# One context buffer refilled by halves, five row buffers, and another opening for a gated attention and mixture-of-experts kernel

## What was changed

The second context buffer goes; the one that is left is filled again by halves of its columns, each once four chunks that read it are done, and the chunks are put in the order of the halves. A fifth buffer for rows of x takes part of its room. In the opening, the small loads are issued by ScalarE's queue, the mask comes in two parts, the wait for all weights is split, PE runs 56 matmuls on a constant tile while it waits, ScalarE runs an Exp on that tile, the first sums and squares are put between the evictions of the projections, and DVE converts the masks behind the first mean. The first chunk of the second sequence moves from the opening into the loop, so that each chunk of a later sequence comes one tile later. In DVE's loop, one step of the positions moves from the end of an iteration to a place inside the next, behind its scaling of scores. The diff below is cut: places where only the index of a row buffer changes from 4 to NX are left out.

```diff
-        ctx_sb = [sb(f"ctx_sb{i}", [P, CC, S], F32, a_mem) for i in range(2)]
+        ctx_sb = sb("ctx_sb", [P, CC, S], F32, a_mem)
         qk = [sb(f"qk{i}", [P, 2, CC, S], F32, a_mem) for i in range(2)]
-        xb = [sb(f"xb{i}", [P, H], F32, a_mem) for i in range(4)]
+        xb = [sb(f"xb{i}", [P, H], F32, a_mem) for i in range(NX)]
         junk = [sb(f"junk{i}", [P, S], BF16, a_mem) for i in range(2)]
...
         scattered = sem("scattered")
 
         CONSTS = 9
+        WARM = 56
         PARTS = 4
-        WEIGHT_TILES = [g for g in range(3, N) if g not in (TB, TB + 1)][0:5 * PARTS]
+        WEIGHT_TILES = [g for g in range(3, N) if g % 4 != 1][0:5 * PARTS]
         SMALL = KH
...
         block = ctx.enter_context(nc.Block())
 
 
-        CHUNKS = [(1, 0, 0), (1, 0, 1), (1, 1, 0), (1, 1, 1), (0, 0, 0), (0, 1, 0), (0, 0, 1), (0, 1, 1)]
...
         def _(sp):
-            def load_ctx(b):
-                sp.dma_start(ctx_sb[b % 2][:], ctxT[b]).then_inc(ctx_loaded[b % 2], 16)
+            def load_ctx(b, n):
+                cols = slice(n * NH, (n + 1) * NH)
+                if b:
+                    sp.wait_ge(proj_done, 8 * b - 4 + 4 * n)
+                sp.dma_start(ctx_sb[:, :, cols], ctxT[b, :, :, cols]).then_inc(ctx_loaded[n], 16)
 
...
                 sp.dma_start(kpm_u8[:], kpm[b].partition_broadcast(P)).then_inc(kpm_loaded, 16)
 
             def load_x(g):
-                sp.dma_start(xb[g % 4][:], x[g * P:(g + 1) * P, :]).then_inc(x_loaded[g % 4], 16)
+                sp.dma_start(xb[g % NX][:], x[g * P:(g + 1) * P, :]).then_inc(x_loaded[g % NX], 16)
 
...
 
-            sp.dma_start(w_qk[:, 1], wkT).then_inc(w_loaded, 16)
-            sp.dma_start(b_qk[:, 1], bkT).then_inc(w_loaded, 16)
-            load_ctx(0)
-            sp.dma_start(w_qk[:, 0], wqT).then_inc(w_loaded, 16)
-            sp.dma_start(b_qk[:, 0], bqT).then_inc(w_loaded, 16)
+            def load_mask(js):
+                sp.dma_start(mask_u8[:, js], mask[js.start * P:js.stop * P].rearrange("(j p) s -> p j s", p=P)).then_inc(mask_loaded[js.start // 2], 16)
+
+            sp.dma_start(w_qk[:, 1], wkT).then_inc(wk_loaded, 16)
+            load_ctx(0, 0)
+            load_ctx(0, 1)
             load_x(0)
-            sp.dma_start(gates[:, 0:1], g_x.partition_broadcast(P)).then_inc(gates_loaded, 16)
-            sp.dma_start(gates[:, 1:2], g_f.partition_broadcast(P)).then_inc(gates_loaded, 16)
-            load_kpm(0)
-            sp.dma_start(mask_u8, mask.rearrange("(j p) s -> p j s", p=P)).then_inc(mask_loaded, 16)
+            load_mask(slice(0, 2))
             load_x(1)
+            load_mask(slice(2, TB))
             for k in range(KH):
                 r = slice(k % QS * 32, k % QS * 32 + 32)
                 sp.dma_start(gw_sb[r, k // QS::2], gwT[:, k].rearrange("(q i) e -> i q e", i=32)).then_inc(small_loaded, 16)
             load_x(2)
             load_x(3)
-            load_ctx(1)
+            load_x(4)
 
             sp.wait_ge(consts_made, CONSTS)
             for half in range(2):
                 r = slice(T + half * P, T + (half + 1) * P)
                 sp.dma_start(h_whole[r], hrow[3][:]).then_inc(rows_cleared, 16)
                 sp.dma_start(out[r, :].rearrange("t (q c) -> t q c", q=QS), hrow[3][:, :, 0:QH]).then_inc(rows_cleared, 16)
+            load_ctx(1, 0)
             for g in range(N):
                 b, j = g // TB, g % TB
-                if 1 <= g < N - 3:
-
-                    sp.wait_ge(x1_stored[(g - 1) % 4], 16 * ((g - 1) // 4 + 1))
+                if 1 <= g <= N - NX:
+
+                    sp.wait_ge(x1_stored[(g - 1) % NX], 16 * ((g - 1) // NX + 1))
                     sp.wait_ge(h_done, g)
-                    load_x(g + 3)
+                    load_x(g - 1 + NX)
                 sp.wait_ge(x1_ready, g + 1)
-                sp.dma_start(out[g * P:(g + 1) * P, :], xb[g % 4][:]).then_inc(x1_stored[g % 4], 16)
+                sp.dma_start(out[g * P:(g + 1) * P, :], xb[g % NX][:]).then_inc(x1_stored[g % NX], 16)
                 if g >= 3:
                     store_h(g - 3)
 
-                if j == 0 and b < B - 2:
-                    sp.wait_ge(proj_done, 8 * (b + 1))
-                    load_ctx(b + 2)
+                if j == 1 and b < B - 1:
+                    load_ctx(b + 1, 1)
+                if j == 5 and b < B - 2:
+                    load_ctx(b + 2, 0)
                 if j == 0 and b < B - 1:
                     sp.wait_ge(kpm_used, b + 1)
...
                 bank = ps_t[:, 0:NH // P].rearrange("p k t -> p (k t)") if b == 0 and i % 2 else ps_j[:]
-                pe.wait_ge(ctx_loaded[b % 2], 16 * (b // 2 + 1))
+                pe.wait_ge(ctx_loaded[n], 16 * (b + 1))
                 behind = 8 * b + i - (1 if b == 0 else 0)
                 if behind > 0:
                     pe.wait_ge(proj_out, behind)
                 for k in range(CC):
-                    mm = pe.matmul(bank, w_qk[:, which, k, o * P:(o + 1) * P], ctx_sb[b % 2][:, k, n * NH:(n + 1) * NH],
+                    mm = pe.matmul(bank, w_qk[:, which, k, o * P:(o + 1) * P], ctx_sb[:, k, n * NH:(n + 1) * NH],
                                    start=(k == 0), stop=(k == CC - 1))
                 mm.then_inc(proj_done, 1)
...
+                else:
+                    pe.wait_ge(proj_out, 8)
                 for k in range(KH):
                     mm = pe.transpose(ps_t[:, k, :], hrow[g % 4][:, k // 2, k % 2 * P:(k % 2 + 1) * P], ident[:])
...
 
-            pe.wait_ge(w_loaded, 16 * 4)
+            pe.wait_ge(consts_made, 1)
+            for _ in range(WARM):
+                pe.matmul(ps_w[:, 0], ones[:], ones[:], start=True, stop=True)
+            pe.wait_ge(wk_loaded, 16)
             for i in range(6):
+                if i == 2:
+                    pe.wait_ge(wq_loaded, 16)
                 project(0, i)
             scores(0)
             project(0, 6)
@@ -443,7 +460,6 @@
             project(0, 7)
             pe.wait_ge(small_loaded, 16 * SMALL)
             pe.wait_ge(consts_made, CONSTS)
-            project(1, 0)
             for g in range(N + 4):
                 if 2 <= g < N + 2:
                     positions(g - 2)
@@ -451,8 +467,8 @@
                     places(g - 4)
                 if 1 <= g <= N:
                     turn_h(g - 1)
-                if g + 1 + TB < N:
-                    project((g + 1) // TB + 1, (g + 1) % TB)
+                if g + TB < N:
+                    project(g // TB + 1, g % TB)
                 if 1 <= g <= N:
                     logits(g - 1)
...
         def _(s):
-            s.wait_ge(w_loaded, 16 * 4)
+            s.dma_start(b_qk[:, 1], bkT).then_inc(bias_loaded, 16)
+            s.dma_start(w_qk[:, 0], wqT).then_inc(wq_loaded, 16)
+            s.dma_start(b_qk[:, 0], bqT).then_inc(bias_loaded, 16)
+            s.dma_start(gates[:, 0:1], g_x.partition_broadcast(P)).then_inc(gates_loaded, 16)
+            s.dma_start(gates[:, 1:2], g_f.partition_broadcast(P)).then_inc(gates_loaded, 16)
+            s.dma_start(kpm_u8[:], kpm[0].partition_broadcast(P)).then_inc(kpm_loaded, 16)
+            s.wait_ge(consts_made, 1)
+            s.activation(junk[0][:, 0:P], ones[:], ACT.Exp).then_inc(table_ready, 1)
+            s.wait_ge(bias_loaded, 32)
 
             def project_out(b, i):
...
-                if g == 1:
-                    s.wait_ge(x_summed, g)
-                if g >= 2:
+                s.wait_ge(x_loaded[g % NX], 16 * (g // NX + 1))
+                if g:
                     s.wait_ge(x_squared, g)
-                s.activation(junk[0][:], xb[g % 4][:], ACT.Identity, accum_out=xsum[:, g % 4:g % 4 + 1]).then_inc(x_summed, 1)
+                s.activation(junk[0][:], xb[g % NX][:], ACT.Identity, accum_out=xsum[:, g % 4:g % 4 + 1]).then_inc(x_summed, 1)
 
             def x_square(g):
                 s.wait_ge(nmean_ready, g + 1)
-                s.wait_ge(x_summed, max(g + 1, 2))
+                s.wait_ge(x_summed, g + 1)
                 if g == 1:
                     s.wait_ge(x_squared, g)
-                s.activation(junk[0][:], xb[g % 4][:], ACT.Square, bias=nmean[:, g % 4:g % 4 + 1],
+                s.activation(junk[0][:], xb[g % NX][:], ACT.Square, bias=nmean[:, g % 4:g % 4 + 1],
...
                     s.dma_start(raw_d[:].rearrange("p m h -> p (m h)")[:, cs],
                                 wd[0].rearrange("p m h -> p (m h)")[:, cs]).then_inc(d_loaded, 16)
 
-            for i in range(6):
-                project_out(0, i)
+            s.wait_ge(table_ready, 1)
+            project_out(0, 0)
+            project_out(0, 1)
+            x_sum(0)
+            project_out(0, 2)
             s.wait_ge(gates_loaded, 32)
             s.activation(tanh_g[:], gates[:], ACT.Tanh).then_inc(tanh_ready, 1)
-            for g in range(2):
-                x_sum(g)
+            project_out(0, 3)
             x_square(0)
+            project_out(0, 4)
+            x_sum(1)
+            project_out(0, 5)
             x_square(1)
```

(78 more changed lines are left out.)

## The computation

```python
qp = jnp.einsum('bsh,oh->bso', q, Wq) + bq          # q = k = ctx_512 (4, 1024, 256)
kp = jnp.einsum('bth,oh->bto', k, Wk) + bk
scores = jnp.einsum('bsh,bth->bst', qp, kp) * scaling * qc_score     # qc_score = _layernorm(x)
scores = jnp.where(attn_mask[None] | key_padding_mask[:, None, :], -jnp.inf, scores)
x = x + jnp.tanh(g_xattn[0]) * jax.nn.softmax(scores, axis=-1)
# experts, on _layernorm(x)
probs = jax.nn.softmax(hidden @ gate_w.T)
w, sel = jax.lax.top_k(probs, K);  w = w / sum(w)
# the first CAP tokens of each expert, in order of tokens, are gathered to inp
h = jax.nn.silu(jnp.einsum('ech,ehi->eci', inp, wg)) * jnp.einsum('ech,ehi->eci', inp, wu)
out = jnp.einsum('eci,eih->ech', h, wd)
x = x + jnp.tanh(g_ffn[0]) * (sum over a token's experts of w * out)
```

## Baseline

| | value |
|---|---|
| median of 3 runs | 1872.34 us (1871.48 to 1873.27) |
| the profiled execution | 1872.16 us, span 1870.4 us |
| PE busy | 1792.6 us (96%) |
| DVE busy | 1452.6 us (78%) |
| ACT busy | 1230.9 us (66%) |
| mean DMA rate | 276 GB/s over the span |

### Profiler output for the unedited kernel

How to read it: one execution, slowest core, us unless ns; L and a number is a source line. 1 busy time by engine, 2 the same in 40 slices (tenths; PEclk the granted TensorE clock), 3 DMA queues, 4 the chain that set the end, 5 groups by cost and what they waited for, 6 DMA issues and landing times.

```text
span 1870.4 us, 37004 instructions
## 1 busy us (share of the span) xinstructions
PE 1792.6 (96%) x12929; PEld 1310.5 (70%) x12993; DVE 1452.6 (78%) x2529; ACT 1230.9 (66%) x1795; POOL 1064.5 (57%) x817
## 2 busy tenths in 40 slices
PE   7999986499999999999999999999999999999997
PEld 3656655377777777777777777777777777777775
DVE  3989997677777777777777777777777777777772
ACT  4989984466666666666666666666666666666662
POOL 1000000766666666666666666666666666666651
PEclk9999996799999999999999999999999999999998
DMA  6577763499999999999999999999999999999992
GB/s 222 201 236 255 254 218 146 156 311 303 301 300 300 301 302 299 302 301 300 301 299 302 302 302 299 301 302 301 300 300 302 300 301 301 302 299 301 301 288 46
DMA packets 92232, 516.96 MB, mean 276 GB/s; under 512 B 17056, under 2 KB 19616, under 8 KB 67744
## 3 DMA queue, kind: packets, MB, share of 16 engines
q1 hardware_dynamic: 46304, 357.59, 48.7%
q0 software_dynamic: 43008, 151.04, 35.0%
q10 hardware_dynamic: 2880, 7.87, 1.5%
HBM read 409.21 MB, written 107.22 MB: 276 GB/s over the span
## 4 chain that ended last, share of the span: by engine, by line
PE 89%; DVE 5%; issue 2%; ACT 1%; POOL 1%; DMA 1%; SPq 0%; POOLq 0%; DVEq 0%; ACTq 0%
PE ps_gu L476 53%; PE ps_d L485 26%; PE ps_s L395 4%; PE ps_l L413 2%; PE ps_j L384 2%; PE ps_t L405 1%; POOL xg L1085 1%; DVE zb L750 1%; DVE xb L906 1%; DVE zb L778 1%; DMA xb<-in_x 0%; PE ps_w L428 0%; PE ps_t L384 0%; DVE at L812 0%; ACT hT L579 0%
## 5 line engine op out<-in xcount | busy, mean ns | idle before, releaser
L1085 POOL DMA_INDIRECT xg<-h_rows,g_idx x512 | 727.8, 1421 | 191.0 <-issue 137.1
L476 PE MATMUL ps_gu<-xT,split_g 128*128 128x256 bf16 x4608 | 536.9, 273 | 24.1 <-DVE xT L980 24.1
L476 PE MATMUL ps_gu<-xT,split_u 128*128 128x256 bf16 x4608 | 534.9, 273 | 0.0
L476 PEld LDWEIGHTS ps_gu<-xT,split_g 128*128 128x128 bf16 x4608 | 452.0, 98 | 91.0 <-issue 24.3
L485 PE MATMUL ps_d<-split_d,act 128*128 128x512 bf16 x2240 | 494.0, 379 | 5.5 <-DVE act L969 2.2
L476 PEld LDWEIGHTS ps_gu<-xT,split_u 128*128 128x128 bf16 x4608 | 451.2, 98 | 52.5
L485 PEld LDWEIGHTS ps_d<-split_d,act 128*128 128x128 bf16 x2304 | 225.3, 98 | 260.6 <-issue 2.3
L684 ACT ACTIVATE ob<-ps_d,wcol 128x512 f32<-128x512 f32 x256 | 171.3, 687 | 345.2 <-PE ps_d L485 345.2
L1105 POOL DMA_INDIRECT out<-ob,s_idx x128 | 205.2, 1603 | 299.6 <-ACT ob L684 217.6
L975 DVE STREAM_TRANSPOSE xt<-xg 128x512 f32<-128x512 f32 x256 | 166.5, 689 | 162.6 <-DMA xg<-h_rows,g_idx 162.6
L959 DVE TENSOR_TENSOR split_d<-raw_d,split_d 128x1536 bf16<-128x1536 f32 x128 | 219.3, 1755 | 74.1 <-ACT split_d L661 74.1
(11 more groups left out here) (96 smaller groups left out, 1372.4 us busy)
## 6 DMA issues: line engine op xcount, KB each, us to landing
raw_d<-in_wd SPq DMA_DIRECT2D x63, 1536.0 KB
raw_g<-in_wg SPq DMA_DIRECT2D x62, 1536.0 KB
raw_u<-in_wu SPq DMA_DIRECT2D x62, 1536.0 KB
h_rows<-hrow SPq DMA_DIRECT2D x34, 640.0 KB, 3.5
xb<-in_x SPq DMA_DIRECT2D x32, 512.0 KB, 4.5
out<-xb SPq DMA_DIRECT2D x32, 512.0 KB, 3.2
xg<-h_rows,g_idx POOLq DMA_INDIRECT x512
ctx_sb<-in_ctxT SPq DMA_DIRECT2D x4, 1024.0 KB, 6.2
```

Of the source, the lines that this page charges most:

```text
L476: mm = pe.matmul(ps_gu[m][:, t, :], w[:, wi, k, m * P:(m + 1) * P], xT[u][:, k, xi, :], start=(k == 0 and (wi, xi) == (0, 0)), stop=(k == ...
L1085: p.indirect_dma_start(out=xg[u][:, g, :], out_offset=None, in_=h_rows, in_offset=bass.IndirectOffsetOnAxis(ap=g_idx[u][:, g:g + 1].bitcas ...
```

## A guess before measuring

TensorE was taken to bound the kernel (busy 96% of the span, 89% of the chain). 1872.3 - 9 (opening) - 2.5 (middle) = 1860.8 us, so 1860.5 us was predicted, range 1854 to 1867.

## Timing with the edit

The kernel now needs 0.91% less time.

The changed kernel takes 1856.66 us (median of 4 runs, 1855.27 to 1858.46) against 1872.8 us for the kernel before on the same chip (median of 4, 1871.48 to 1877.62). The ratio is 0.9909, with a 95% interval of 0.9894 to 0.9925, so it is 16.1 us faster. The profiled execution took 1855.57 us, its span is 1853.8 us, 16.6 us shorter than before.

What follows compares the result with a forecast made beforehand.

Steps and rivals of the forecast that it cites:

- the opening: Start of the kernel to the first transpose, which should start near 35.5 instead of 44.74 us: 9 us saved.
- the middle: Stretch where ScalarE waits 3.7 us for rows of x; fifth buffer and half-size context loads save about 2.5 us.
- the third row sum: Opening, ScalarE: the sum of the third x tile, begun only at 37.80 us, comes earlier, saving about 5 us more.
- a cost of 0.2 us at its new place: The chunk moved out of the opening into a tile at the end of the stage costs 0.2 us there.
- The matmuls on constants: Opening: TensorE busy before data lands, so first projections of 3.78 and 2.86 us take 1.72 each, saving 3.2 us.
- The further 1 us from waiting for less data: Opening: waiting for the first weight and half a context alone saves perhaps 1 us.
- both signs: Middle, where ScalarE waits for x: TensorE busy 29.25 of 32 us, granted clock 0.95; most should go, about 2.5 us.
- The step of the positions: DVE's loop: moving it earlier only smooths the order, DVE's sum of work is the same; counted as nothing.

## Looking back

### Why the prediction was right, and where its terms missed

The prediction was 1860.5 us with a range of 1854 to 1867, in two terms: 9 us in the opening and 2.5 us in the middle. Measured are 1856.66 us against 1872.8 us. The direction and the place are right, and the main term is right in sum; the gain as a whole is 4 to 5 us larger than was said.

**Main cause: the opening, 8.9 us of the 16.6 us by which the span shrank.** DVE's scaling of scores for the fourth row tile starts at 44.09 us and not at 53.01. From then on TensorE takes 8.33 us a tile in both kernels, without a pause, as long as tiles hold projection chunks (but for one late load in the kernel before, told below), so what is won ahead stays won. The prediction had said 9 us.

**Its parts were split wrongly.** The step that failed is that the third row sum on ScalarE, coming earlier, would be worth about 5 us. With that sum alone put back the stretch from the first to the fourth tile took 22.5 us against 21.0: it is worth 1.5 us. The prediction read one engine's late instruction and put the lateness down to its place in the queue. But that sum also waited for the projection chunk of the next sequence, as the chain of the kernel before shows:

```profile
35.22 1.97 PE ps_j L384 x4
37.19 0.03 issue
37.21 0.02 ACT qk L530
```

ScalarE had to evict this chunk first and began the sum at 37.80 us; with the chunk in the loop and the sum alone at its old place it began at 30.63 us, 2.8 us earlier when counted from the first tile. The prediction counted the chunk only as a cost of 0.2 us at its new place; with the chunk put back into the opening the kernel took 1861.0 us, and its trace gives some 2.0 us of the opening to it. In the loop it costs little, because the tiles at the end of the stage have no chunk and TensorE waits in them: one more of them now takes TensorE's 8.33 us instead of about 8.2. Another 1.0 us of the stretch from the first to the fourth tile is in neither part alone, and the runs don't show whether it comes from both together or from other parts of the new order.

**The matmuls on constants: right.** Predicted 3.2 us, measured 2.8: without them the first two chunks took 3.75 and 2.90 us again, with them 1.96 and 1.72, and the way from the first chunk to the first scaling of scores took 17.9 us instead of 15.2. The Trainium skill, "TensorE: Matmul & The Clock Gate", Part 1, says that an idle array runs at 1.2 GHz and reaches 2.4 GHz only once it has been busy; the shorter durations agree, though the rows of the profile give a granted clock of 1.00 there. The further 1 us from waiting for less data was 0.2 us: the first chunk started at 7.92 and not 8.08 us, though in other kernels with the same loads it started as early as 6.25. Another 1.5 us before the first scaling is left; in the kernel before, that scaling waited for DVE's and ScalarE's earlier work and now it waits for TensorE, so it goes with their new order, which was not tested alone.

**The middle was mis-sized: 4.9 us, not 2.5.** In the kernel before, one row load was queued 1.5 us behind a context load of 1 MB and landed 9 us after its issue, and ScalarE waited 3.7 us for it (SyncE's queue, then ScalarE):

```profile
111.30 0.43 SPq L293 DMA_DIRECT2D ctx_sb<-in_ctxT  x1
...
112.79 0.40 SPq L299 DMA_DIRECT2D xb<-in_x  x1
...
121.82 1.06 ACT L539 ACTIVATE junk<-xb 128x1024 bf16<-128x1024 f32 x1 [3.67 <-DMA xb<-in_x]
```

```profile
124.45 2.00 PE L413 MATMUL ps_l<-gw_sb,hT 128*128 128x64 f32 x16 [2.75 <-ACT hT L579]
126.28 5.35 PE L395 MATMUL ps_s<-qk 128*128 128x512 f32 x8
```

The pause and the slow scores make 2.75 + 1.70 = 4.45 us, nearly all of the term; on DVE the tile took 13.04 us where 8.2 are usual. The prediction had read both signs, 29.25 busy us of 32 and a granted clock of 0.95, and still discounted ScalarE's 3.7 us to 2.5. The term must be read on the engine that sets the pace, or as the length of the tile. The cause is shown from two sides: with halves of the context loads as the only change to the kernel before, the tile took 8.6 us, and with four row buffers in the changed kernel it took 8.3 us as well. So it was the large load, and not the number of buffers, which the prediction had left undecided; the fifth buffer is worth 1.4 us between the fourth and the 25th tile of the changed kernel (174.8 us with it, 176.1 without). The Trainium skill, "DMA: Bandwidth & Descriptors", Queues, rings and completion order, says that "on each SDMA engine descriptors are consumed in ring order"; a row behind a context load in the same queue agrees with that. The runs don't tell this order apart from the mere volume in flight (345 GB/s between 112 and 116 us), as none of them moved either load to another queue.

**Not counted: 3.7 us in the last tiles and behind them.** TensorE has short pauses there between its groups (1.1 to 1.6 us), and its granted clock falls: to 0.66 over single windows of 5 us among the tiles, and in the changed kernel to 0.50 (1.2 GHz) from 295 to 305 us, behind them. The stretches of the last tiles in windows of 5 us (columns: window, length, PE busy with its count, granted clock, DMA share, GB/s), the kernel before first:

```profile
235.00:240.00 5.00, 5.00 (x18) 0.66 0.74 248
...
245.00:250.00 5.00, 5.00 (x16) 0.66 0.68 231
...
280.00:285.00 5.00, 5.00 (x12) 0.66 0.46 184
```

```profile
245.00:250.00 5.00, 4.78 (x19) 0.66 0.81 286
...
255.00:260.00 5.00, 5.00 (x20) 0.67 0.49 176
```

The tiles on which they fall took 9.46, 9.70 and 9.48 us before, and 9.08 and 9.69 us after, where 8.2 are usual; one stretch more or less goes with most of the 2.2 us over the last tiles, and one group of logits at 2.00 instead of 3.67 us with the 1.6 us behind them. From the last scaling of scores to the table it took 29.8 us in the changed kernel, but 31.3 with the step of the positions put back and 31.4 with that step in place and only four row buffers, so no part of the change can be named for it. The slow tiles number three in each of the three kernels that have the next sequence's first chunk in the opening, and one to three in the five that have it in the loop: its place may bear on them, and it is not shown. The change also spreads the preparation of the first expert's weights over tiles up to the 29th, where it ended with the 25th before; this was never undone alone. So this gain is seen but its cause is open. The step of the positions was counted as nothing, and no run shows that it is more: from the fourth to the 32nd tile the kernel without it took 233.1 us, with it 234.1. Lost were 0.2 us between the 13th and the 25th tile and 0.8 us in the expert part, which took 1545.0 to 1547.7 us in the eight kernels profiled, all with the same expert code.

The sum by the trace: 8.9 + 4.9 - 0.2 + 2.2 + 1.6 - 0.8 = 16.6 us.

### What to carry to other kernels

When an opening is rearranged, follow each engine's queue to the same instruction: a late operation of one engine is worth only what no other queue holds back, and work that can wait moves best to a stage where its engine has to wait for another. When a load that is needed at once shares a queue with larger ones that aren't, send the large ones in parts, before more buffers are spent on it. And price a late transfer by what the engine that sets the pace lost, its pause and its slow time behind it, or by how much longer the whole tile took.

### What the runs showed of the hardware

- The granted clock in the rows doesn't tell of the slow first chunks. In the kernel before, between 9 and 10 us and between 10 and 11 us, the rows (columns: window, length, PE busy with its count, granted clock, DMA share, GB/s) say 1.00 while a chunk takes 3.78 us that later takes 1.72:

```profile
9.00:10.00 1.00, 1.00 (x3) 1.00 0.28 67
10.00:11.00 1.00, 1.00 (x3) 1.00 0.51 179
```

- The new opening hangs on a single load, the first half of the second sequence's context. It is issued at 18 to 20 us; in the three kernels whose chain runs through it, it took 10.4 to 12.0 us to land, and TensorE waited 1.0 to 2.2 us for it in four of the six kernels that have this opening, while the changed kernel's own profile shows no such wait. So two kernels can differ by 1 or 2 us there without an edit that bears on it, and a term of that size is better read from the trace than from medians. Only one execution of each kernel was profiled, so how much this load scatters from run to run is not shown.
